# A two-layer graph network kernel: two small PSUM copies moved from VectorE to ScalarE, blocks copied out of PSUM two banks at a time, and one more one-hot tile made on ScalarE

## Chip, cores and metric

The kernel runs on one core of one Trainium2 chip. The metric is the device time of one execution in microseconds (us). The time before is 111.24 us, the median of three runs (110.83 to 111.32).

## The reference

`x` has 625 nodes of 256 features; `src` and `dst` hold 10,625 edges (`dst` sorted), and each edge has a weight. Two blocks follow each other, each a layer norm with ReLU, a graph network and a residual:

```python
h = jnp.maximum(_layernorm(x), 0.0)
# three edge convolutions: m = concat(h[dst], h[src] - h[dst]) @ W + b; segment mean over dst; relu
x = x + concat(h, h1, h2, h3) @ Wf + bf
h = jnp.maximum(_layernorm(x), 0.0)
# weighted adjacency: segment_sum(edge_weight * (h @ W)[src], dst) + bias; batch norm; relu
x = x + ...
```

The kernel turns the edge list into two dense 625 x 625 matrices once: `counts` (how many edges go from node s to node r) and the summed edge weights (`parts`, two half-precision parts of each weight). All later aggregation is dense matmul.

## The kernel before

The work of each engine is an order written out by hand; semaphores join the engines.

**The build (the first 41 us).** The edges are 85 tiles of 125. For tile t a source one-hot `src_hot[:, t % 36]` (125 edges x 626 nodes) is made by `source_tile(t)`: on VectorE by one compare (L591), on ScalarE by an Abs (`distance`, L948) and a Relu (L951). Which tiles ScalarE makes stands in `SCALAR_EARLY, SCALAR_NEXT, SCALAR_LATER`: tiles 0, 4, 22, 27, then 34 and 38 after row 0, 52 after row 1, 71 after row 2. VectorE makes the other 77 in ascending order, and between them the windows of destination one-hots (`plain_window` L580, `weighted_window` L587, one pair for each 17 tiles). A tile can be made when its slot in the ring of 36 is free.

The matrices are built as 5 x 5 blocks of 125 x 125, by rows r. TensorE multiplies, for each tile that touches row r and for each block s of 0 to 4, the source one-hot by the window, into PSUM bank s (`place`, L1286). Row 0 goes tile by tile through all blocks. Rows 1 to 4 go in two halves: first half of the tiles for s = 0 to 4, then the second half for s = 0 to 4 (11 placements a block in rows 1 to 3, 10 in row 4). So block s of a row is complete when its second half is done (`block_built`), and TensorE may only begin block s of the next row when ScalarE has copied it out: it waits for `parts_copied` at `NB * (r - 1) + s + 1`. ScalarE does this in `copy_block(r, s)`: one ACTIVATE for `counts` (125 elements per partition), one for `parts` (250).

ScalarE's list for the rows is: copies of row r, then the source tiles of `SCALAR_LATER[r]`, then for r = 1 a weight conversion, for r = 3 `h0_hi`, then the copies of row r + 1. In row 4, ahead of block 4, TensorE has one further matmul, `sum_counts(1)` (L1261), and the wait for block 4's copy sits on it. Behind block 4's first half it reads a flag into a register.

**The start.** TensorE turns edge indices and weights from rows to columns (banks "edges", "weights", "parts"; L1161, L1164, L1168). VectorE computes `rel` (L573) and copies two of those results out, `edge_cols` (L575, which every source tile reads) and `weight_parts` (L624, which every weighted window reads); ScalarE copies `parts_f`. TensorE then runs ten dummy matmuls (`keep_warm(10)`, L1154). When x has landed, VectorE makes the layer norm's statistics (`stats` L544, `moments`), ScalarE the square root (`rstd`, L936), VectorE `shift`, ScalarE `h` (L982), and TensorE transposes it (`turn_h0`, L1183) between the tiles of row 0 that `jobs` names.

**After the build** (from 40.8 us on) TensorE runs the dense matmuls of the layers (L1385, L1142 to L1144).

Of the kernel before, what the change touches and what calls it, by code (L numbers as in the profile page):

```python
# [28 lines left out]
F32 = mybir.dt.float32  # L29
# [6 lines left out]
ACT = mybir.ActivationFunctionType  # L36
AX = mybir.AxisListType

P = 128
# [5 lines left out]
NB = 5  # L45
BLK = NODES // NB
EP = 125
TILES = EDGES // EP
PER = TILES // NB
# [12 lines left out]
EPS = 1e-5  # L62

FULL = 112
SCALAR_EARLY, SCALAR_NEXT, SCALAR_LATER = (0, 4), (22, 27), {0: (34, 38), 1: (52,), 2: (71,)}
SCALAR_TILES = SCALAR_EARLY + SCALAR_NEXT + sum(SCALAR_LATER.values(), ())
DEV_AT, BAD_AT, VECS_AT, DIFF_AT = 5, 13, 26, 33
U_AT = (30, 38, 42)
# [86 lines left out]
def gnn_kernel(nc, x, src, dst, edge_weight, W0, b0, W1, b1, W2, b2, Wf, bf, W4, b4, gamma, beta, out):  # L155
    with ExitStack() as ctx:
        def psum(name, shape, dt):
            return ctx.enter_context(nc.psum_tensor(name, shape, dt))
# [115 lines left out]
        h4_rows = pre[0:BLK, 0:NB * D].rearrange("p (b d) -> p b d", b=NB)  # L274
        fence = ctx.enter_context(nc.sbuf_tensor("arena", [P, arena_top[0] + 32], U8))

        bank = [psum(f"bank{i}", [P, 512], F32) for i in range(8)]
        built4 = [bank[i][:, :].rearrange("p (k n) -> p k n", k=SLOW_KINDS) for i in range(NB)]
        built = [built4[i][:, 0:KINDS, :] for i in range(NB)]

# [235 lines left out]
        def _(dve):  # L516
# [36 lines left out]
            def scale_shift(blocks, ready):  # L553
# [18 lines left out]
            dve.wait_ge(padding_ready, 2)  # L572
            dve.tensor_tensor(rel[:, :, 0:PER], e2[:, 1, :].rearrange("p (c j) -> p c j", c=NB),  # L573
                              base_id[:, :, 0:PER], ALU.subtract).then_inc(rel_ready, 1)
            dve.tensor_copy(edge_cols[:, :, :], e2).then_inc(edge_cols_ready, 1)  # L575

            def plain_window(c):
                ids = pair_id[:, :, :].unsqueeze(1).to_broadcast([EP, PAIRS, WINDOW, 2])
# [10 lines left out]
            def source_tile(t):  # L589
                if t not in SCALAR_TILES:  # L590
                    dve.tensor_scalar(src_hot[:, t % RING, 0:IDS], node_id[:, 0:IDS], edge_cols[:, 0, t:t + 1], None,  # L591
                                      ALU.is_equal).then_inc(src_hot_vector, 1)
# [12 lines left out]
                                  ALU.subtract).then_inc(u_lo_ready, n)  # L605

            def deviations():
                dve.wait_ge(weight_cols_ready, 1)
                dve.scalar_tensor_tensor(out=dev[:, 1, :], in0=parts_f[:, 0, :], scalar=WEIGHT_SCALE, in1=p3[:, 2, :],
                                         op0=ALU.mult, op1=ALU.not_equal).then_inc(weight_parts_ready, 1)  # L610
                step.add(dve.scalar_tensor_tensor(out=dev[:, 0, :].rearrange("p (c j) -> p c j", c=NB), in0=rel[:, :, 0:PER],
                                                  scalar=-(WINDOW - 1) / 2, in1=window_scale[:, :, :], op0=ALU.add,
                                                  op1=ALU.mult))
                step.wait()
                dve.wait_ge(weight_parts_ready, 2)
                dve.tensor_reduce(dev_max[:, :], dev[:, :, :].rearrange("p v t -> p (v t)"), AX.X, ALU.max,
                                  apply_absolute_value=True).then_inc(dev_ready, 1)

            dve.wait_ge(rel_ready, 1)
            plain_window(0)  # L620
            groups.wait_filled(dve, "parts")
            p3 = groups.bank["parts"][0:EP, 0:3 * TILES].rearrange("p (v t) -> p v t", v=3)
            p2 = groups.bank["parts"][0:EP, 0:2 * TILES].rearrange("p (v c j) -> p c v j", v=2, c=NB)
            dve.tensor_copy(weight_parts[:, :, :, 0:PER], p2).then_inc(weight_parts_ready, 1)  # L624
            dve.wait_ge(weight_parts_ready, 1)
            weighted_window(0)
            dve.wait_ge(x_loaded, 32)
            for b in range(NB):
                moments_of(b)
            variances(range(NB))  # L630
            dve.wait_ge(edge_cols_ready, 1)
            source_tile(1)
            scale_shift(range(NB), norm_ready)
            for t in range(2, TILES):
                if t == DEV_AT:
                    deviations()
                if t == BAD_AT:
                    dve.wait_ge(dev_ready, 1)
                    dve.tensor_scalar(bad[:, :], dev_max[:, :], 0.5, None, ALU.is_gt).then_inc(bad_ready, 1)
                if t % PER == PER - 2 and t // PER + 1 < NB:  # L640
                    plain_window(t // PER + 1)
                    weighted_window(t // PER + 1)
                if t in U_AT:
                    blocks = U0_BLOCKS[U_AT.index(t)]
                    low_rows(("u", 0, blocks[0]), blocks[0], blocks[-1] + 1, len(blocks))
                if t == DIFF_AT:
                    difference(0)
                if t == FLAG_AT:
                    groups.wait_filled(dve, "dev")
                    dve.tensor_scalar(flag[:, :], groups.bank["dev"][0:1, 0:1], 0.5, None, ALU.is_gt).then_inc(flag_ready, 1)  # L650
                if t == VECS_AT:
                    dve.wait_ge(vecs_loaded, 16 * 6)
                if t >= RING:
                    dve.wait_ge(*last_half(t - RING))
                source_tile(t)
# [31 lines left out]
            with dve.If(general > 0):  # L687
                dve.wait_ge(block_built, NB * NB)
                dve.wait_ge(parts_copied, NB * NB)
                dve.memset(slow_hot[:, IDS:OH], 1.0)  # L690
                dve.memset(parts[:, :, :, 1, :], 0.0)
                for k in range(2):
                    dve.tensor_copy(weight_cols[:, :], parts_f[:, k, :]).then_inc(parts_ready, 1)
                    dve.wait_ge(parts_ready, 2 * k + 1)
# [222 lines left out]
        def _(act):  # L917
# [8 lines left out]
            nc.scalar.activation(root_table[:, :], ident[0:1, 0:1], ACT.Sqrt)  # L926
            act.wait_ge(edge_weights_loaded, 16)
            nc.scalar.activation(row_parts[:, 0, :], weight_rows[:, :], ACT.Copy, scale=WEIGHT_SCALE).then_inc(row_high_ready, 1)
            groups.wait_filled(act, "weights")
            copy(parts_f[:, 0, :], groups.bank["weights"][0:EP, 0:TILES]).then_inc(weight_cols_ready, 1)  # L930

            def root(o, variance):
# [59 lines left out]
            def copy_block(r, s):  # L992
# [8 lines left out]
                else:  # L1001
                    copy(to, block).then_inc(counts_copied, 1)
                nc.scalar.activation(parts[:, r, s, :, :], built[s][0:BLK, 1:KINDS, 0:BLK], ACT.Copy,  # L1003
                                     scale=1.0 / WEIGHT_SCALE).then_inc(parts_copied, 1)

            act.wait_ge(row_signs_ready, 1)
            for r in range(NB):
                for s in range(NB):
                    copy_block(r, s)
                    if r == 0 and s == 2:  # L1010
                        high_rows(("u", 0, 2), 2, 2)
                    if r == 0 and s == 4:
                        act.wait_ge(penalty_ready, 1)
                        high_rows(("u", 0, 4), 4)
                    if r == 1 and s >= NB - 2:
                        if s == NB - 2:
                            act.wait_ge(vecs_loaded, 16 * 6)
                        own_terms(0, (0,) if s == NB - 2 else (1, 2, 3))
                for t in SCALAR_LATER.get(r, ()):
                    if t >= RING:  # L1020
                        act.wait_ge(*last_half(t - RING))
                    source_tile(t)
                if r == 1:
                    act.wait_ge(raw_loaded[1], 16)
                    high_part(wb[1][0][:, :, :], raw[1][:, KF:2 * KF, :])
                if r == 3:
                    act.wait_ge(h0_t_ready, NB)
                    for f in range(KF):
                        copy(h0_hi[:, f, 0:NODES], h0_t[:, f, 0:NODES]).then_inc(h0_hi_ready, 1)
# [108 lines left out]
        def _(pe):  # L1138
# [31 lines left out]
            ins.then_inc(filled, 1)  # L1170
            pe.wait_ge(constants_ready, 3)
            pe.wait_ge(padding_ready, 1)
            keep_warm(10)

            def turn_dev():
                pe.wait_ge(bad_ready, 1)
# [84 lines left out]
                return pe.matmul(o[:, 0:e - a], degree_r[0:rows, :], part[0:rows, NB - 1, a:e], start=opens, stop=closes,  # L1261
                                 skip_group_check=True)

            jobs = {2: (0,), 4: (1,), 6: (2,), 9: (3, 4)}
            assert max(jobs) < len(window_pieces(0))
            made = [0, 0]

# [243 lines left out]
```

## Time and profile before

| | |
|---|---|
| time, median of 3 runs | 111.24 us (110.83 to 111.32) |
| the profiled execution's own time | 111.21 us |
| its span, first to last instruction | 109.4 us |
| TensorE busy | 98.6 us, 90% |
| VectorE busy | 87.9 us, 80% |
| ScalarE busy | 63.8 us, 58% |

How to read it: an engine's busy share is an average over stages with different limits, so the chain of waits and the single rows around a wait count for more than the shares. L591 is line 591 of the kernel before. The 1.8 us between span and time lie outside the instructions.

### The profile page before, as it was taken

Reading aid. Unit: us, or ns where it says so; the run is one execution under the profiler, and the core shown is the slowest. Engines: PE = TensorE matmul, PEld = TensorE weight load, DVE = VectorE, ACT = ScalarE, POOL = GpSimd, SP = SyncE. Lnnn points to the kernel's source line nnn. Section 1 sums busy time; section 2 is a strip of 40 time slices with the busy share of each in tenths; the row PEclk is TensorE's granted clock in tenths of the full one; section 3 lists DMA queues with packets and bytes.
Section 4 is the critical chain, followed back from the end, with each engine's and each line's share of the span. In section 5 each row is a group of like instructions: output and inputs, shape, how many; then the busy total and the mean of one; then the engine's idle time right before and its main releaser. Section 6 shows DMA issues by size and latency. Waiting matters only on the chain.

```text
span 109.4 us, 2712 instructions
## 1 busy us (share of the span) xinstructions
PE 98.6 (90%) x1050; PEld 91.8 (84%) x1050; DVE 87.9 (80%) x257; ACT 63.8 (58%) x154; POOL 20.8 (19%) x27
## 2 busy tenths in 40 slices
PE   0395999979999999999999999999999999999950
PEld 0333898867799989999999999999999999999840
DVE  2589999999999998999953599940999989808960
ACT  1595999998699989302858133557513153423540
POOL 7200000000000059100399920192000000000000
PEclk9999999999999999999999999999999999999999
DMA  1984930000030000000050200000000000000035
GB/s 28 260 186 93 328 115 0 0 6 3 3 99 0 6 0 9 6 0 3 0 192 13 88 0 0 6 0 0 0 6 0 0 0 0 0 0 6 0 76 158
DMA packets 7008, 4.63 MB, mean 42 GB/s; under 512 B 2175, under 2 KB 6994, under 8 KB 6994
## 3 DMA queue, kind: packets, MB, share of 16 engines
q1 hardware_dynamic: 6068, 3.68, 12.4%
q10 hardware_dynamic: 926, 0.75, 2.6%
q8 instruction: 10, 0.16, 0.6%
q14 instruction: 4, 0.03, 0.1%
HBM read 3.79 MB, written 0.64 MB: 40 GB/s over the span
## 4 chain that ended last, share of the span: by engine, by line
PE 72%; DVE 17%; DMA 5%; issue 1%; ACTq 1%; ACT 0%; DVEq 0%
PE bank L1385 14%; PE bank L1286 12%; PE bank L1142 12%; PE bank L1143 11%; PE bank L1144 11%; DVE src_hot L591 8%; DMA x_in<-in_x_dram 5%; PE bank L1216 4%; PE bank L1423 2%; PE bank L1363 2%; DVE stats L544 2%; DVE stats L864 1%; PE bank L1468 1%; DVE x_in L895 1%; DVE dst_hot L587 1%
## 5 line engine op out<-in xcount | busy, mean ns | idle before, releaser
L591 DVE TENSOR_SCALAR src_hot<-node_id,edge_cols 125x626 f16<-125x626 f16 x77 | 23.6, 379 | 0.0
L1286 PE MATMUL bank<-dst_hot,src_hot 125*128 125x84 f16 (+6 forms) x505 | 20.1, 195 | 1.3 <-DVE src_hot L591 1.1
L1286 PEld LDWEIGHTS bank<-dst_hot,src_hot 125*128 125x128 f16 x505 | 18.8, 98 | 2.8 <-DVE src_hot L591 1.8
L1385 PE MATMUL bank<-counts,u_lo 125*128 125x312 f32 (+3 forms) x60 | 16.7, 308 | 0.0
L1068 ACT ACTIVATE h_hi<-pre 128x312 fp32r<-128x312 f32 (+1 forms) x12 | 5.6, 466 | 16.4 <-DVE pre L757 16.4
L1385 PE MATMUL bank<-counts,u_hi 125*128 125x312 f32 (+3 forms) x48 | 14.0, 307 | 0.0
L1143 PE MATMUL bank<-wf_hi,h_lo 128*125 128x256 f32 x40 | 11.3, 281 | 0.0
L1142 PE MATMUL bank<-wf_hi,h_hi 128*125 128x256 f32 x40 | 11.3, 281 | 0.0
L1144 PE MATMUL bank<-wf_lo,h_hi 128*125 128x256 f32 x40 | 11.2, 281 | 0.0
L1385 PEld LDWEIGHTS bank<-counts,u_lo 125*128 125x128 f32 (+1 forms) x60 | 11.0, 189 | 0.0
L1003 ACT ACTIVATE parts<-bank 125x250 f32<-125x250 f32 x25 | 10.2, 411 | 0.0
L496 POOL TENSOR_TENSOR h_lo<-h_t,h_hi 128x625 fp32r<-128x625 f32 x2 | 3.0, 1529 | 35.9 <-DVE src_hot L591 35.9
L490 POOL TENSOR_TENSOR parts<-parts 125x625 f32<-125x625 f32 x5 | 6.4, 1299 | 16.8 <-DVE wd_lo L660 9.6
L773 DVE TENSOR_TENSOR weights_lo<-bank,weights_hi 125x500 fp32r<-125x500 f32 (+1 forms) x7 | 3.9, 615 | 6.6 <-ACT weights_hi L922 6.6
L1385 PEld LDWEIGHTS bank<-counts,u_hi 125*128 125x128 f32 (+1 forms) x48 | 9.0, 188 | 0.0
L964 ACT ACTIVATE own<-bank,vecs 128x312 f32<-128x312 f32 (+1 forms) x12 | 6.3, 523 | 4.4 <-PE bank L1144 3.1
L757 DVE TENSOR_TENSOR pre<-pre,own 128x312 f32<-128x312 f32 (+1 forms) x12 | 7.2, 603 | 0.4
L1144 PEld LDWEIGHTS bank<-wf_lo,h_hi 128*125 128x125 f32 x40 | 7.4, 186 | 0.0
L1143 PEld LDWEIGHTS bank<-wf_hi,h_lo 128*125 128x125 f32 x40 | 7.4, 186 | 0.0
L1142 PEld LDWEIGHTS bank<-wf_hi,h_hi 128*125 128x125 f32 x40 | 7.4, 186 | 0.0
L753 DVE TENSOR_TENSOR pre<-bank,inv_count 128x312 f32<-128x312 f32 (+1 forms) x12 | 5.7, 477 | 1.3 <-PE bank L1385 1.3
L948 ACT ACTIVATE distance<-node_id,edge_cols 125x626 f16<-125x626 f16 x8 | 6.6, 830 | 0.1
(144 smaller groups left out, 250.0 us busy)
## 6 DMA issues: line engine op xcount, KB each, us to landing
raw<-in_L_gnn_W_dram SPq DMA_DIRECT2D x3, 512.0 KB, 6.6
x_in<-in_x_dram ACTq DMA_DIRECT2D x1, 560.0 KB
raw<-in_L_gnn_Wf_dram SPq DMA_DIRECT2D x1, 512.0 KB, 3.7
out_dram<-x_in SPq DMA_DIRECT2D x2, 168.0 KB
wf<-in_L_gnn_Wf_dram SPq DMA_DIRECT2D x1, 256.0 KB, 7.6
raw<-in_L_gnn_Wf_dram SPq DMA_DIRECT2D x1, 256.0 KB, 2.7
raw<-in_L_gnn_W_dram SPq DMA_DIRECT2D x1, 256.0 KB, 2.7
out_dram<-x_in SPq DMA_DIRECT2D x2, 112.0 KB
```

The costliest lines, as they stand in the source:

```text
L490: pool.tensor_tensor(part[:, :, 0, :], part[:, :, 0, :], part[:, :, 1, :], ALU.add).then_inc(weights_summed, 1)
L591: dve.tensor_scalar(src_hot[:, t % RING, 0:IDS], node_id[:, 0:IDS], edge_cols[:, 0, t:t + 1], None, ALU.is_equal).then_inc(src_hot_vector, 1)
L753: dve.tensor_tensor(pre_t[:, f, a:e], groups.bank[("z", l, q)][:, 0:e - a], inv_count[:, a:e], ALU.mult).then_inc(z_read, 1)
L757: dve.tensor_tensor(pre_t[:, f, a:e], pre_t[:, f, a:e], own[:, f, a:e], ALU.add).then_inc(z_ready, 1)
L948: nc.scalar.activation(distance[:, :], node_id[:, 0:IDS], ACT.Abs, bias=edge_cols[:, 0, t:t + 1], scale=-1.0).then_inc(distance_ready, 1)
L964: nc.scalar.activation(own[:, f, a:e], groups.bank[("own", l, q)][:, 0:e - a], ACT.Identity, bias=vecs[:, KF * l + f:KF * l + f + 1]).then ...
L1003: nc.scalar.activation(parts[:, r, s, :, :], built[s][0:BLK, 1:KINDS, 0:BLK], ACT.Copy, scale=1.0 / WEIGHT_SCALE).then_inc(parts_copied, 1)
L1142: pe.matmul(o, lh, rh, start=start, stop=False)
L1143: pe.matmul(o, ll, rh, start=False, stop=False)
L1144: return pe.matmul(o, lh, rl, start=False, stop=stop)
L1286: return pe.matmul(built[s][:, :, n0:n0 + n], src_hot[:, t % RING, BLK * s:BLK * s + P], dst_hot[:, c, :, j // 2, c0:c0 + n, j % 2], start ...
L1385: ins = pe.matmul(bank[KF * h + f][:, 0:e - a], u[0:n, k, P * f:P * (f + 1)], counts[0:n, k, a:e], start=False, stop=(k == NB - 1 and u is ...
```

## The change

It has five parts. VectorE's copies of `edge_cols` and `weight_parts` go to ScalarE, ahead of `parts_f`; in their place VectorE makes source tiles 1 and 2 ahead of the statistics and tile 3 where tile 1 was. In rows 0 to 3, blocks 0 and 1 are copied out together, and blocks 2 and 3, by `copy_pair`: one ACTIVATE for both `counts` (250 elements) and one for both `parts` (500), which wait until the second of the two blocks is complete; the eight banks become one PSUM tensor for that. Source tile 69 goes from VectorE to ScalarE, which makes it after row 2's copies and ahead of tile 71. `high_rows(("u", 0, 2))` moves behind block 3. The dummy matmuls are nine, and the first transpose of h stands ahead of tile 3, not of tile 2. A `memset` in the branch for other inputs, which these inputs don't enter, is split.

```diff
-SCALAR_EARLY, SCALAR_NEXT, SCALAR_LATER = (0, 4), (22, 27), {0: (34, 38), 1: (52,), 2: (71,)}
+SCALAR_EARLY, SCALAR_NEXT, SCALAR_LATER = (0, 4), (22, 27), {0: (34, 38), 1: (52,), 2: (69, 71)}
...
-        bank = [psum(f"bank{i}", [P, 512], F32) for i in range(8)]
+        all_banks = psum("all_banks", [P, 8 * 512], F32)
+        bank = [all_banks[:, 512 * i:512 * (i + 1)] for i in range(8)]
+        built_pairs = all_banks[:, :].rearrange("p (b k n) -> p b k n", b=8, k=SLOW_KINDS)
...
-            dve.tensor_copy(edge_cols[:, :, :], e2).then_inc(edge_cols_ready, 1)
...
             def deviations():
+                groups.wait_filled(dve, "parts")
...
             plain_window(0)
-            groups.wait_filled(dve, "parts")
             p3 = groups.bank["parts"][0:EP, 0:3 * TILES].rearrange("p (v t) -> p v t", v=3)
-            p2 = groups.bank["parts"][0:EP, 0:2 * TILES].rearrange("p (v c j) -> p c v j", v=2, c=NB)
-            dve.tensor_copy(weight_parts[:, :, :, 0:PER], p2).then_inc(weight_parts_ready, 1)
             dve.wait_ge(weight_parts_ready, 1)
             weighted_window(0)
+            dve.wait_ge(edge_cols_ready, 1)
+            source_tile(1)
+            source_tile(2)
             dve.wait_ge(x_loaded, 32)
             for b in range(NB):
                 moments_of(b)
             variances(range(NB))
-            dve.wait_ge(edge_cols_ready, 1)
-            source_tile(1)
+            source_tile(3)
             scale_shift(range(NB), norm_ready)
-            for t in range(2, TILES):
+            for t in range(4, TILES):
...
-            groups.wait_filled(act, "weights")
+            act.wait_ge(rel_ready, 1)
+            groups.wait_filled(act, "edges")
+            copy(edge_cols[:, :, :],
+                 groups.bank["edges"][0:EP, 0:2 * TILES].rearrange("p (v t) -> p v t", v=2)).then_inc(edge_cols_ready, 1)
+            groups.wait_filled(act, "parts")
+            act.wait_ge(padding_ready, 1)
+            copy(weight_parts[:, :, :, 0:PER],
+                 groups.bank["parts"][0:EP, 0:2 * TILES].rearrange("p (v c j) -> p c v j", v=2, c=NB)).then_inc(weight_parts_ready, 1)
             copy(parts_f[:, 0, :], groups.bank["weights"][0:EP, 0:TILES]).then_inc(weight_cols_ready, 1)
...
+            def copy_pair(r, s):
+
+                act.wait_ge(block_built, NB * r + s + 2)
+                copy(counts[0:BLK, s:s + 2, BLK * r:BLK * (r + 1)],
+                     built_pairs[0:BLK, s:s + 2, 0, 0:BLK]).then_inc(counts_copied, 2)
+                nc.scalar.activation(parts[:, r, s:s + 2, :, :], built_pairs[0:BLK, s:s + 2, 1:KINDS, 0:BLK], ACT.Copy,
+                                     scale=1.0 / WEIGHT_SCALE).then_inc(parts_copied, 2)
...
-                    copy_block(r, s)
-                    if r == 0 and s == 2:
+                    if r < NB - 1 and s < NB - 1:
+                        if s % 2:
+                            copy_pair(r, s - 1)
+                    else:
+                        copy_block(r, s)
+                    if r == 0 and s == 3:
                         high_rows(("u", 0, 2), 2, 2)
...
-            keep_warm(10)
+            keep_warm(9)
...
-            jobs = {2: (0,), 4: (1,), 6: (2,), 9: (3, 4)}
+            jobs = {3: (0,), 4: (1,), 6: (2,), 9: (3, 4)}
```

VectorE's instructions at the start, before, from `rel` to `dev`, with the semaphores that each waits for (a trailing x2 is a count):

```order
L573 TENSOR_TENSOR rel<-bank,base_id 125x5x17 [waits padding_ready,constants_ready,filled]
L575 COPY edge_cols<-bank 125x170
L580 TENSOR_TENSOR dst_hot<-pair_id,rel 125x504 [waits rel_ready]
L624 CAST weight_parts<-bank 125x10x17 [waits filled]
L587 TENSOR_TENSOR dst_hot<-dst_hot,weight_parts 125x1008 [waits window_ready,weight_parts_ready]
L544 BN_STATS stats<-x_in 125x6 [waits x_loaded]
...
L591 TENSOR_SCALAR src_hot<-node_id,edge_cols 125x626 [waits edge_cols_ready]
L558 RECIPROCAL rstd<-rstd 125x5 [waits std_ready]
L560 SCALAR_TENSOR_TENSOR shift<-moments,rstd 125x5 [waits vector_steps]
L591 TENSOR_SCALAR src_hot<-node_id,edge_cols 125x626 x2
L609 SCALAR_TENSOR_TENSOR dev<-parts_f,bank 125x85 [waits weight_cols_ready]
```

The same place after the change:

```order
L575 TENSOR_TENSOR rel<-all_banks,base_id 125x5x17 [waits padding_ready,constants_ready,filled]
L581 TENSOR_TENSOR dst_hot<-pair_id,rel 125x504 [waits rel_ready]
L588 TENSOR_TENSOR dst_hot<-dst_hot,weight_parts 125x1008 [waits window_ready,weight_parts_ready]
L592 TENSOR_SCALAR src_hot<-node_id,edge_cols 125x626 [waits edge_cols_ready]
L592 TENSOR_SCALAR src_hot<-node_id,edge_cols 125x626
L546 BN_STATS stats<-x_in 125x6 [waits x_loaded]
...
L592 TENSOR_SCALAR src_hot<-node_id,edge_cols 125x626
L560 RECIPROCAL rstd<-rstd 125x5 [waits std_ready]
L562 SCALAR_TENSOR_TENSOR shift<-moments,rstd 125x5 [waits vector_steps]
L611 SCALAR_TENSOR_TENSOR dev<-parts_f,all_banks 125x85 [waits weight_cols_ready,filled]
```

The two copies are gone; source tiles 1 and 2 stand ahead of the statistics, tile 3 takes the place of tile 1, and `dev` follows `shift` directly. (The rest of the `stats` and `moments` rows, the same in both, is left out.)

ScalarE's instructions from the copy of row 2's block 2 to row 3's block 1, before:

```order
L922 ACTIVATE counts<-bank 125x125
L1003 ACTIVATE parts<-bank 125x250
L922 ACTIVATE counts<-bank 125x125
L1003 ACTIVATE parts<-bank 125x250
L999 ACTIVATE counts<-bank,edgeless_row,row_sign 128x125
L1003 ACTIVATE parts<-bank 125x250
L948 ACTIVATE distance<-node_id,edge_cols 125x626
L951 ACTIVATE src_hot<-distance 125x626
L922 ACTIVATE counts<-bank 125x125
L1003 ACTIVATE parts<-bank 125x250
L922 ACTIVATE counts<-bank 125x125
L1003 ACTIVATE parts<-bank 125x250
```

And after the change, from the copy of row 2's blocks 2 and 3 to that of row 3's blocks 2 and 3:

```order
L924 ACTIVATE counts<-all_banks 125x2x125
L1020 ACTIVATE parts<-all_banks 125x500
L1008 ACTIVATE counts<-all_banks,edgeless_row,row_sign 128x125
L1012 ACTIVATE parts<-all_banks 125x250
L957 ACTIVATE distance<-node_id,edge_cols 125x626
L960 ACTIVATE src_hot<-distance 125x626
L957 ACTIVATE distance<-node_id,edge_cols 125x626
L960 ACTIVATE src_hot<-distance 125x626
L924 ACTIVATE counts<-all_banks 125x2x125
L1020 ACTIVATE parts<-all_banks 125x500
L924 ACTIVATE counts<-all_banks 125x2x125
L1020 ACTIVATE parts<-all_banks 125x500
```

Two copies of 125 and two of 250 elements have become one of 250 (2x125) and one of 500, and behind block 4 (L1008 and L1012 are its copy) a second pair `distance`, `src_hot` stands ahead of row 3's first copy: tile 69, then tile 71.

## Rows read from the trace of the kernel before

**Rows 1.** The page's head and the chain: start us, us, what.

```profile
span 109.4 us, 2712 instructions
...
22.91 1.78 PE bank L1286 x45
...
39.00 0.42 PE bank L1286 x9
39.45 1.33 PE bank L1286 x41
```

**Rows 2.** Timeline, VectorE: start us, us, engine, line, operation, count, [idle before <- releaser].

```profile
6.02 0.68 DVE L587 TENSOR_TENSOR dst_hot<-dst_hot,weight_parts 125x1008 f16<-125x1008 f16 x1
...
7.13 1.73 DVE L544 BATCH_NORM_STATS2 stats<-x_in 125x6 f32<-125x256 f32 x5 [0.43 <-DMA x_in<-in_x_dram]
...
9.19 0.35 DVE L591 TENSOR_SCALAR src_hot<-node_id,edge_cols 125x626 f16<-125x626 f16 x1
9.95 0.67 DVE L591 TENSOR_SCALAR src_hot<-node_id,edge_cols 125x626 f16<-125x626 f16 x2
```

**Rows 3.** Timeline, the start on TensorE and ScalarE.

```profile
4.95 0.60 PE L1168 MATMUL bank<-ident_h,row_parts 85*125 85x85 f16 x4
...
9.31 0.30 ACT L936 ACTIVATE rstd<-moments,eps 125x5 f32<-125x5 f32 x1 [0.69 <-DVE moments L550]
...
10.72 0.43 PE L1183 MATMUL bank<-ident,h 125*128 125x125 f32 x2 [0.79 <-ACT h L982]
```

**Rows 4.** Timeline, TensorE in row 1, around the wait for tiles 32 to 35.

```profile
21.27 0.66 PE L1286 MATMUL bank<-dst_hot,src_hot 125*128 125x84 f16 x7
22.61 0.53 PE L1286 MATMUL bank<-dst_hot,src_hot 125*128 125x54 f16 x4 [0.68 <-DVE src_hot L591]
```

**Rows 5.** Timeline, ScalarE in rows 0 and 1.

```profile
17.09 0.58 ACT L922 ACTIVATE u_hi<-bank 125x512 fp32r<-125x512 f32 x1
17.56 0.27 ACT L922 ACTIVATE counts<-bank 125x125 fp32r<-125x125 f32 x1
17.72 0.38 ACT L1003 ACTIVATE parts<-bank 125x250 f32<-125x250 f32 x1
...
20.63 0.85 ACT L948 ACTIVATE distance<-node_id,edge_cols 125x626 f16<-125x626 f16 x1
...
22.34 0.82 ACT L948 ACTIVATE distance<-node_id,edge_cols 125x626 f16<-125x626 f16 x1
...
23.82 0.26 ACT L922 ACTIVATE counts<-bank 125x125 fp32r<-125x125 f32 x1
```

**Rows 6.** Timeline, ScalarE from row 2's block 4 to row 3's block 0.

```profile
33.10 0.52 ACT L999 ACTIVATE counts<-bank,edgeless_row,row_sign 128x125 fp32r<-128x125 f32 x1
33.44 0.45 ACT L1003 ACTIVATE parts<-bank 125x250 f32<-125x250 f32 x1
33.70 0.89 ACT L948 ACTIVATE distance<-node_id,edge_cols 125x626 f16<-125x626 f16 x1
34.62 0.72 ACT L951 ACTIVATE src_hot<-distance 125x626 f16<-125x626 f16 x1
...
35.57 0.27 ACT L922 ACTIVATE counts<-bank 125x125 fp32r<-125x125 f32 x1 [0.22 <-PE bank L1286]
```

**Rows 7.** Timeline, TensorE in rows 2 to 4 (35.35 is tile 69's first placement).

```profile
32.81 0.36 PE L1261 MATMUL bank<-counts,degree_r 128*128 128x250 f32 x1
...
35.35 0.18 PE L1286 MATMUL bank<-dst_hot,src_hot 125*128 125x9 f16 x1
...
37.01 0.34 PE L1286 MATMUL bank<-dst_hot,src_hot 125*128 125x30 f16 x5
...
38.23 0.36 PE L1261 MATMUL bank<-counts,degree_r 128*128 128x250 f32 x1
```

**Rows 8.** Timeline, VectorE: tiles 69 (second of the first row) and 84 (second of the last).

```profile
34.62 0.67 DVE L591 TENSOR_SCALAR src_hot<-node_id,edge_cols 125x626 f16<-125x626 f16 x2
...
38.73 0.67 DVE L591 TENSOR_SCALAR src_hot<-node_id,edge_cols 125x626 f16<-125x626 f16 x2
```

More of the change, by code:

```diff
@@ L690, in _ @@
                 dve.memset(slow_hot[:, IDS:OH], 1.0)
-                dve.memset(parts[:, :, :, 1, :], 0.0)
+                for r in range(NB):
+                    dve.memset(parts[:, r, :, 1, :], 0.0)
                 for k in range(2):
```

## The prediction

> **What bounds the kernel now.** I read the chain of waits first, then the timeline around each wait that TensorE has in the build. From 22.91 us on the chain is nearly all TensorE [rows 1], and after 40.8 us it doesn't wait for another engine for more than some hundredths. Ahead of that VectorE makes the one-hot tiles without a pause from 7.13 us on, where x lands [rows 2]. TensorE catches up with it once, in row 1: seven placements begin from 21.27 on at 0.04 us each, then tile 32 comes at 21.72, tile 33 at 22.61, and tile 35 behind them [rows 4]. Without waits the step behind tile 35 would begin at about 21.62; it begins at 22.95 (of the 45 placements that start from 22.91 on [rows 1], the second). So TensorE loses 1.33 us there, all of it to VectorE. Two later waits are small. Tile 69 is ready on VectorE at 34.62 + 0.67 = 35.29 and placed at 35.35 [rows 7, 8], where TensorE could have taken it at 35.18: 0.17 us. Tile 84 is ready at 38.73 + 0.67 = 39.40 [rows 8]; nine placements from 39.00 on need 9 x 0.03 = 0.27 us and the next stands at 39.45 [rows 1]: 0.18 us.
>
> What I need is where VectorE gains, and how late ScalarE may be. The reader is to see in rows 6 that ScalarE idles only 0.22 us ahead of row 3's first copy, which then waits for the block itself. Before the row-4 work that needs this copy there is more room: the copy is out at 35.57 + 0.41 = 35.98 (one block's pair of copies, 17.56 to 17.56 + 0.41, from 0.16 for the first and about 0.26 for the second), and TensorE's second placement of row 4 stands at 37.01 [rows 5 to 7], the first 0.03 earlier at 36.98. Slack: 1.0 us.
>
> **The front.** VectorE loses two copies, and has 0.43 us idle ahead of 7.13 [rows 2]. A tile costs it 0.67 - 0.38 = 0.29 us of its queue (two end 0.67 after the first begins, one lasts 0.38 [rows 2]; 0.09 overlap). After the change the weighted window waits for ScalarE's `weight_parts`, which waits for TensorE's bank "parts", full at 4.95 + 0.60 = 5.55 [rows 3]. With 0.05 us from engine to engine (tile 84 above: 39.40 to 39.45) and 0.30 for a copy of 170 elements (0.27 for 125, 0.38 for 250 [rows 5]), it is out at 5.90. The window begins at 5.95 instead of 6.02, and takes 0.68 - 0.09 of the queue. Tiles 1 and 2 follow, to 6.54 + 0.58 = 7.12, just as x lands. The statistics aren't late, tile 3 sits where tile 1 sat (9.19), and what stood at 9.95 as tiles 2 and 3 is gone: everything behind is 2 x 0.29 = **0.58 us** earlier. ScalarE starts its own tiles 0.5 us later, and had 0.69 us idle ahead of the root at 9.31 [rows 3]: covered, by 0.19 us. If that cover were gone, each tenth would come off the 0.58.
>
> TensorE in row 0 is held by ScalarE's h at 10.72 [rows 3] and then by its own matmuls until tile 32, so neither `keep_warm(9)` nor the moved transpose counts. The 0.58 us fit into the 1.33 us of row 1. Tile 34 is ScalarE's: begun at 20.63 [rows 5], ready 1.65 later, and 0.2 us earlier with the cheaper row-0 copies, at 22.08. Tile 35, VectorE's, comes at 22.3 and decides. **TensorE gains 0.58 at row 1.** ScalarE's next steps (own terms, tile 52) follow TensorE's results, so up to row 2 all shifts together. Below I use the clock of before; 0.58 is subtracted at the end.
>
> **Pairs.** The trace has no copy across two banks. Lower bound: a 500-element copy is nearest to the 512-element `u_hi`, which takes 0.58 and lets the next begin 17.56 - 17.09 = 0.47 later [rows 5]; 250 elements cost 0.26. A pair: 0.26 + 0.47 = 0.73 us, against 2 x 0.41 = 0.82. Upper bound: no saving, 0.83. I take 0.73, since the number of elements sets these rows, and a saving of about 0.05 us for each instruction that falls away. The Trainium skill (ScalarE: Activation LUTs, What ACT_TABLE_LOAD costs) states 186 ns and 0.833 ns per element for such an ACTIVATE, with about 93 ns overlapped, so it would give 0.09 us for each instruction removed, 0.19 for a pair. By that the sum at the end would be 0.25 us lower; the rows of this trace show half of it.
>
> But a pair waits for its second block. Row 2's block 3 is complete, by its last placement, 0.42 us ahead of 32.81 [rows 7] (block 4's 11 placements, at (37.01 - 35.39) / 4 = 0.40 for a block), and ScalarE starts on a block 0.22 us behind its last placement (35.35 to 35.57 [rows 6, 7]): second pair from 32.61 to 33.34. Block 4's copy stood at 33.10, so ScalarE is **0.24 us later** at the source tiles, 33.94 for 33.70.
>
> **Tile 69 on ScalarE.** It is ready 34.62 + 0.72 - 33.70 = 1.65 us after its start [rows 6], at 35.59, placed at 35.64. VectorE's was placed at 35.35. TensorE is **0.29 later**. VectorE in turn is 0.29 ahead, so the 0.18 us at tile 84 disappears. Taken alone these nearly cancel.
>
> **What is late next.** Behind tile 69 comes tile 71: 22.34 - 20.63 = 1.71 us from one `distance` to the next, and 23.82 - 22.34 = 1.48 from the second to the first copy [rows 5]. Row 3's first pair begins at 33.94 + 1.71 + 1.48 = 37.13, where a copy stood at 35.57. It is out at 37.13 + 0.26 + 0.58 = 37.97, seen by TensorE at 38.03. TensorE wants to begin row 4 at 36.98 + 0.29 = 37.27: it waits 0.76 us. Queued behind are the whole of row 4 and all sums. Blocks 1 to 3 need 0.32 us each, the copies 0.73 for two, so ScalarE stays behind: row 3's block 4 starts at 37.13 + 1.46 = 38.59 and is out 0.34 + 0.45 later (as 33.10 and 33.44 [rows 6]), at 39.38. TensorE's `sum_counts(1)`, which waits for it, runs at 39.44 and not at 38.23 [rows 7]: **1.21 us late**. Row 4's own copies are ScalarE's usual distance behind TensorE and add nothing.
>
> **Sum.** 1.21 - 0.18 (tile 84) - 0.03 (part of the flag read ahead of 39.00 passes during the wait) = 1.00 late, less 0.58: **+0.42 us**. The profiled execution's own time is 111.21, which gives 111.63. It is 0.03 under the median of the runs, so I say 111.65 against 111.24. Everything behind 40.8 us is TensorE's own work and shifts as one.
>
> A measurement of this kernel can tell about 0.5%, 0.56 us, from no change: 110.68 and 111.80.
>
> **Rivals.**
> - *The deeper stall (slower).* The same mechanism, with the pair at its upper bound: 0.1 us on the second pair of row 2 and 0.2 on the two of row 3, +0.3. Or `weight_parts` is later than 5.90 by two tenths, the tiles run past 7.12 and x's statistics wait: +0.2. From +0.14 on over my sum it counts as slower. It gives 111.85 to 112.2. For it: nothing in rows shows a two-bank read. Against: the copies in rows 5 go by elements alone. 0.25.
> - *The gain is kept (faster).* ScalarE is not late for row 4. It must then reach row 3's first pair by 36.4, 0.7 us earlier than I have it; the 0.58 and the 0.18 remain, less a few hundredths at tile 69: -0.7, or 110.5. For it: the 1.0 us of slack. Against: the added tile alone costs 1.7, and of ScalarE's idle time only 0.22 lies in this stretch [rows 6]. Halfway, with ScalarE 0.4 earlier (a cheaper tile, the skill's price of an instruction): 111.0 to 111.3, no change. Together 0.27: 0.15 for the first, 0.12 for the second.
> - *TensorE's clock.* It now idles from about 9.1 to 10.72, 1.6 us, where before a gap of 0.8 [rows 3] left it at its upper level (placements every 0.04 us behind it). Should it fall to 1.2 GHz, the 0.04 us placements and the projections between 12.7 and 21.5 double for a time; the slack of 1.33 - 0.58 = 0.75 us is used up after as much extra time, and each further microsecond counts: 112.5 or more. 0.05.
>
> The forecast itself has 0.43 (111.3 to 111.85). Faster takes the 0.15 and a little of its neighbours: 0.17. Slower takes the rival's 0.25, the clock, and the forecast's upper end near 111.80: 0.33. Same: 0.50. The range from 110.8 to 112.2 leaves out the full gain and the clock. The forecast's own range is 111.3 to 111.85.
>
> **What would show it.** Right: tile 5 on VectorE at 10.6 and not 11.2; TensorE behind tile 35 at about 22.4; a wait for tile 69 on ScalarE; ScalarE's first pair of row 3 around 36.55 in real time (37.13 - 0.58); a wait of TensorE of about 0.8 us at row 4's first placement, with ScalarE's `parts` as releaser, and a smaller one at L1261. A pair at 0.73 us. Wrong: no wait at row 4 (then the gain is kept), statistics later than 7.13, or placements at 0.07 us in row 0.

## The result: 112.11 us, 1.0% slower than before

The changed kernel takes 112.11 us (median of six runs, 111.85 to 112.33), the kernel before 111.0 in the same comparison (110.83 to 111.32). The ratio is 1.0105, with a 95% interval of 1.0085 to 1.0125. The profiled execution took 112.27 us, with a span of 110.4. My forecast of +0.42 started from 111.24, the median of three runs; beside six runs the kernel before is 0.24 lower, so my time of 111.65 is 0.46 us too low, and my difference 0.69.

The chain of waits of the changed kernel, from row 1 to the first sums (start us, us, what):

```profile
21.97 0.31 DVE src_hot L592
...
22.32 0.28 PE all_banks L1307 x2
...
31.58 0.38 ACT counts L924
...
33.84 0.71 ACT distance L957
...
34.58 0.73 ACT src_hot L960
35.31 0.04 issue
35.36 1.39 PE all_banks L1307 x34
...
36.88 0.36 ACT counts L924
37.24 0.49 ACT parts L1020
37.73 0.04 issue
37.77 1.56 PE all_banks L1307 x36
39.33 0.18 PE all_banks L1282
39.52 0.34 PE all_banks L1307 x9
39.85 0.20 issue
40.05 1.58 PE all_banks L1307 x50
```

Before, this stretch was TensorE's alone but for a few hundredths, as in these two lines of the chain of before:

```profile
33.17 2.16 PE bank L1286 x60
35.35 3.06 PE bank L1286 x81
```

Now it goes through ScalarE from 31.58 on: row 2's pairs, tile 69, a short piece of TensorE, then row 3's first pair. The timeline of ScalarE in the same execution answers to [rows 6]:

```profile
32.37 0.38 ACT L924 ACTIVATE counts<-all_banks 125x250 fp32r<-125x250 f32 x1
32.64 0.58 ACT L1020 ACTIVATE parts<-all_banks 125x500 f32<-125x500 f32 x1
33.11 0.46 ACT L1008 ACTIVATE counts<-all_banks,edgeless_row,row_sign 128x125 fp32r<-128x125 f32 x1
33.45 0.39 ACT L1012 ACTIVATE parts<-all_banks 125x250 f32<-125x250 f32 x1
33.71 0.83 ACT L957 ACTIVATE distance<-node_id,edge_cols 125x626 f16<-125x626 f16 x1
34.58 0.73 ACT L960 ACTIVATE src_hot<-distance 125x626 f16<-125x626 f16 x1
35.40 0.82 ACT L957 ACTIVATE distance<-node_id,edge_cols 125x626 f16<-125x626 f16 x1
36.25 0.72 ACT L960 ACTIVATE src_hot<-distance 125x626 f16<-125x626 f16 x1
36.88 0.36 ACT L924 ACTIVATE counts<-all_banks 125x250 fp32r<-125x250 f32 x1
37.14 0.58 ACT L1020 ACTIVATE parts<-all_banks 125x500 f32<-125x500 f32 x1
37.60 0.38 ACT L924 ACTIVATE counts<-all_banks 125x250 fp32r<-125x250 f32 x1
...
38.67 0.41 ACT L1012 ACTIVATE parts<-all_banks 125x250 f32<-125x250 f32 x1
```

A pair takes 37.60 - 36.88 = 0.72 us. Two tiles, 33.71 to 36.88, take 3.17, and row 3's first copy out is at 37.14 + 0.58 = 37.72. TensorE there answers to [rows 7]:

```profile
35.36 1.77 PE L1307 MATMUL all_banks<-dst_hot,src_hot 125*128 125x9 f16 x45 [0.31 <-ACT src_hot L960]
37.77 1.56 PE L1307 MATMUL all_banks<-dst_hot,src_hot 125*128 125x9 f16 x36 [0.65 <-ACT parts L1020]
39.16 0.36 PE L1282 MATMUL all_banks<-counts,degree_r 128*128 128x250 f32 x1
39.36 0.49 PE L1307 MATMUL all_banks<-dst_hot,src_hot 125*128 125x9 f16 x9
40.05 1.58 PE L1307 MATMUL all_banks<-dst_hot,src_hot 125*128 125x60 f16 x50 [0.20 <-issue]
```

The wait for tile 69 and that for row 3's copies both name ScalarE. The idle figures count only where the array stood empty; from start to start, row 4 begins 0.79 us later than TensorE would have. And the front (VectorE's timeline) answers to [rows 2]:

```profile
5.22 0.25 DVE L575 TENSOR_TENSOR rel<-all_banks,base_id 125x85 f16<-125x85 f32 x1 [0.40 <-PE all_banks L1182]
...
6.24 0.68 DVE L588 TENSOR_TENSOR dst_hot<-dst_hot,weight_parts 125x1008 f16<-125x1008 f16 x1 [0.32 <-ACT weight_parts L924]
6.84 0.67 DVE L592 TENSOR_SCALAR src_hot<-node_id,edge_cols 125x626 f16<-125x626 f16 x2
7.43 1.72 DVE L546 BATCH_NORM_STATS2 stats<-x_in 125x6 f32<-125x256 f32 x5
```

The statistics begin at 7.43 with no idle time ahead of them, while x had landed at 6.68 in this execution. They wait for the two source tiles, not for x.

### The profile page after: what moved, and what is told of

It is laid out like the page before. It is cut to its first block, busy times and chain, and to the rows that moved or that the text cites. A ratio compares the mean times of both kernels' runs of the same rounds, so it can differ in the third digit from the quotient of the medians.

```text
span 110.4 us, 2707 instructions
## 1 busy us (share of the span) xinstructions
PE 99.2 (90%) x1049; PEld 92.1 (83%) x1049; DVE 87.2 (79%) x254; ACT 65.0 (59%) x142; POOL 20.8 (19%) x27
## 2 busy tenths in 40 slices
DMA packets 7009, 4.63 MB, mean 42 GB/s; under 512 B 2175, under 2 KB 6994, under 8 KB 6994
## 4 chain that ended last, share of the span: by engine, by line
PE 69%; DVE 18%; ACT 4%; DMA 3%; issue 2%; DVEq 0%; SPq 0%; ACTq 0%
PE all_banks L1406 14%; PE all_banks L1163 12%; PE all_banks L1165 11%; PE all_banks L1164 11%; PE all_banks L1307 9%; DVE src_hot L592 8%; PE all_banks L1237 4%; DMA edge_rows_i<-in_dst_dram 3%; PE all_banks L1444 2%; PE all_banks L1384 2%; DVE stats L546 1%; DVE dst_hot L588 1%; DVE stats L866 1%; PE all_banks L1489 1%; ACT counts L924 1%
## 5 line engine op out<-in xcount | busy, mean ns | idle before, releaser
L1307 PEld LDWEIGHTS all_banks<-dst_hot,src_hot 125*128 125x128 f16 x505 | 19.1, 98 | 3.1 <-issue 0.9
L1307 PE MATMUL all_banks<-dst_hot,src_hot 125*128 125x84 f16 (+6 forms) x505 | 20.2, 196 | 1.5 <-ACT parts L1020 0.6
L1406 PE MATMUL all_banks<-counts,u_lo 125*128 125x312 f32 (+3 forms) x60 | 16.8, 310 | 0.0
L1406 PE MATMUL all_banks<-counts,u_hi 125*128 125x312 f32 (+3 forms) x48 | 14.0, 307 | 0.0
L1163 PE MATMUL all_banks<-wf_hi,h_hi 128*125 128x256 f32 x40 | 11.3, 282 | 0.0
L1164 PE MATMUL all_banks<-wf_hi,h_lo 128*125 128x256 f32 x40 | 11.2, 281 | 0.0
L1165 PE MATMUL all_banks<-wf_lo,h_hi 128*125 128x256 f32 x40 | 11.2, 281 | 0.0
L1406 PEld LDWEIGHTS all_banks<-counts,u_lo 125*128 125x128 f32 (+1 forms) x60 | 11.0, 189 | 0.1
L1406 PEld LDWEIGHTS all_banks<-counts,u_hi 125*128 125x128 f32 (+1 forms) x48 | 9.0, 188 | 0.0
L1165 PEld LDWEIGHTS all_banks<-wf_lo,h_hi 128*125 128x125 f32 x40 | 7.4, 186 | 0.0
```

Of the source, the lines that this page charges most:

```text
L1163: pe.matmul(o, lh, rh, start=start, stop=False)
L1164: pe.matmul(o, ll, rh, start=False, stop=False)
L1165: return pe.matmul(o, lh, rl, start=False, stop=stop)
L1307: return pe.matmul(built[s][:, :, n0:n0 + n], src_hot[:, t % RING, BLK * s:BLK * s + P], dst_hot[:, c, :, j // 2, c0:c0 + n, j % 2], start ...
L1406: ins = pe.matmul(bank[KF * h + f][:, 0:e - a], u[0:n, k, P * f:P * (f + 1)], counts[0:n, k, a:e], start=False, stop=(k == NB - 1 and u is ...
```

## The experiments

All are compared with the kernel before on the same chip. Its median was 110.98 us beside e1 to e4, 110.96 beside e5 to e8 and 110.9 beside e9 to e11. "The front" is the part of the change that touches the start: the two copies on ScalarE, source tiles 1 to 3 earlier, nine dummies and the later transpose.

**e1: tile 69 back on VectorE.**

```diff
-... {0: (34, 38), 1: (52,), 2: (69, 71)}
+... {0: (34, 38), 1: (52,), 2: (71,)}
```

> The changed kernel with tile 69 back on VectorE; front and pairs stay. My theory (two source tiles in a row on ScalarE make row 3's copies late, and TensorE waits for them): TensorE's wait at row 4's first placement (0.8 us) and the lateness at sum_counts(1) go, the 0.18 us at tile 84 come back, the front's gain of 0.3 to 0.6 us stays. 110.4 to 110.7 us, about 1.4 us under the changed kernel. Rival (the pairs are the cost, since they wait for their second block): still 111.5 or more, with a wait for the releaser of a pair in rows 3 or 4.

Measured: 110.9 us, ratio 0.9996 (0.9982 to 1.001). 1.2 us under the changed kernel, so tile 69 on ScalarE is the loss. The time is 0.2 over my upper figure: the front's gain is smaller than I had it. In its profile row 4 begins at 36.36 behind row 3 without a pause, but TensorE still waits 0.13 for the second pair of row 3, and row 4's second half begins 0.47 behind the last placement of the first, where it was 0.27.

**e2: single blocks again, tile 69 stays.**

```diff
-                    if r < NB - 1 and s < NB - 1:
-                        if s % 2:
-                            copy_pair(r, s - 1)
-                    else:
-                        copy_block(r, s)
+                    copy_block(r, s)
```

> The changed kernel with each block copied by itself again; front and tile 69 stay. My theory: ScalarE begins tile 69 0.24 us earlier, but five single copies in row 3 take 0.2 us longer than two pairs and one, so block 4 of row 3 is out at the same time within 0.1 us: 112.0 to 112.15 us, and the wait at row 4's first placement falls from 0.8 to about 0.3 us with more waits behind it. Rival (pairs are the cost): 111.0 or less.

Measured: 111.88 us, ratio 1.0084 (1.0067 to 1.0101). The pairs aren't the main loss; without them 0.2 of the 1.1 us are gone. The edit leaves `high_rows` of u behind block 3. The chain of this kernel:

```profile
36.52 0.16 ACT counts L924
36.68 0.27 ACT parts L1012
...
38.26 0.33 ACT counts L1008
38.59 0.28 ACT parts L1012
38.87 0.04 issue
38.91 0.38 PE all_banks L1278
```

All five copies of row 3 stand in the chain one behind the other, until block 4 lets TensorE into `sum_counts(1)` (L1278 here). TensorE waits 0.46 us at row 4's first placement (start to start, less the 0.04 of a placement), 0.11 at each of the next three blocks and 0.26 at `sum_counts(1)`.

**e3: the kernel before with tile 69 on ScalarE, nothing else.**

> The kernel before with tile 69 on ScalarE as the only edit. My theory: tile 69 is placed at about 35.4 us as before, row 3's block 4 is out 1.16 us later, the wait at tile 84 (0.18) falls away, the flag read costs 0.13 more: 1.0 to 1.15 us slower than before, 112.0 to 112.2. Rival (tile 69 alone is covered by ScalarE's 1.0 us of slack): 111.0 to 111.3.

Measured: 112.1 us, ratio 1.0092 (1.0077 to 1.0108). One number in one tuple brings the whole 1.1 us. Its profile shows waits of 0.46 us at row 4's first placement, 0.11 at each of the next three blocks and 0.27 at `sum_counts(1)`, as e2 does. The two kernels differ in the front, and e2 is 0.22 us lower by the medians (0.1 by the ratios).

**e4: the front alone** (pairs off as in e2, tile 69 as in e1, `high_rows` of u back behind block 2).

> The front alone (two copies on ScalarE, source tiles 1 to 3 earlier, nine dummies, the later transpose); single blocks, tile 69 on VectorE. My theory: row 1's wait for tiles 33 to 35 is 0.3 to 0.6 us shorter and nothing gives it back: 110.4 to 110.7 us. Where the edge indices land as late as in the profile after, 0.3; where as in the profile before, 0.58. Rival (the front shift is given back at the late placements, which VectorE or ScalarE bound): 110.9 to 111.1.

Measured: 110.88 us, ratio 0.9996 (0.9979 to 1.0013), and two of its twelve runs at 111.7. The gain is 0.1, below my 0.3 to 0.6. The time is nearly the rival's, but its mechanism, a gain given back at the late placements, is not what e6 shows below. The profiled execution took 111.68. Its TensorE timeline in row 0:

```profile
12.90 0.73 PE L1303 MATMUL all_banks<-dst_hot,src_hot 125*128 125x60 f16 x10
13.44 1.74 PE L1222 MATMUL all_banks<-raw,h_t 128*125 128x256 f32 x5
```

The projections of u (L1222) begin every 0.43 us, where they begin every 0.216 in the profiles of before and after: half the clock, 1.2 GHz, up to 14.3 us.

**e5: the pairs alone, on the kernel before** (the one PSUM tensor, `copy_pair`, and `high_rows` behind block 3, as in the diff of the change).

> The kernel before with the block pairs as the only edit. My theory: a pair takes 0.73 us against 0.82, but it waits for its second block; in row 3 the second pair comes out about 0.3 us later than the single copy of block 2 did, TensorE waits 0.1 us in row 4, and its queue runs dry over the flag read (gap 0.4 to 0.5 instead of 0.27): 0.1 to 0.35 us slower than before, 111.1 to 111.3. Rival (pairs are cheaper copies and nothing else): 110.8 to 111.0, with the gap at the flag read as before.

Measured: 111.1 us, ratio 1.0015 (1.000 to 1.003): +0.15 us, the low end. Waits: 0.12 us for row 3's second pair, and 0.40 from start to start at the flag read.

**e6: the front alone, with ten dummies and the old place of the first transpose.**

```diff
-            keep_warm(9)
+            keep_warm(10)
-            jobs = {3: (0,), 4: (1,), 6: (2,), 9: (3, 4)}
+            jobs = {2: (0,), 4: (1,), 6: (2,), 9: (3, 4)}
```

> The front alone, with ten dummy matmuls and the first transpose ahead of tile 2 again. In the profile of the front alone the granted clock reached its upper level only at 14.3 us, against 8.1 in the profile before, and two of its twelve runs took 111.7. Theory A (nine dummies and the longer pause behind them let the clock come late in some executions): the runs at 111.4 to 111.7 go, and the median falls to 110.7 to 110.85. Theory B (the moment at which the clock comes up is by chance, whatever the dummies): median 110.8 to 111.0 and a late run now and then.

Measured: 110.78 us, ratio 0.9988 (0.9978 to 0.9998), all twelve runs between 110.59 and 110.89. That speaks for A, and so do the 75 runs of the kernel before beside these experiments, all with ten dummies, none above 111.29. It isn't settled: of the kernels with nine dummies, e1, e4 and e9 had one, two and two runs out of twelve at 111.45 to 112.05, but e7 none in twelve, and the changed kernel and e2 none in six that stand out. The edit also moved the transpose, so the dummies aren't tested by themselves.

The late placements give nothing back here: from the step behind tile 35 to the first sums TensorE takes 17.87 us, in the second profile of before (e8) 17.88. In the profile the first sums begin 0.39 us earlier than in e8's (40.23, not 40.62), and over all runs the span is 0.29 shorter on average (108.83, not 109.12). The time is only 0.18 lower, because it is 1.93 us longer than the span on average, and 1.81 in the kernel before beside it. The same difference is 1.93 to 1.97 in e4, e7 and e10, and 1.80 to 1.83 in the kernel before, the changed kernel, e1, e2, e3, e5, e9 and e11. So these four kernels, e6 among them, lose 0.1 us or a little more outside their instructions. No run shows why.

**e7: the front alone, the weight difference behind tile 35, one ScalarE copy later.**

```diff
-DEV_AT, BAD_AT, VECS_AT, DIFF_AT = 5, 13, 26, 33
+DEV_AT, BAD_AT, VECS_AT, DIFF_AT = 5, 13, 26, 36
...
-                    if r == 0 and s == 4:
-                        act.wait_ge(penalty_ready, 1)
-                        high_rows(("u", 0, 4), 4)
...
+                    if t == 34:
+                        act.wait_ge(penalty_ready, 1)
+                        high_rows(("u", 0, 4), 4)
```

> The front alone, with the weight difference (0.6 us of VectorE) behind tile 35 and not ahead of tile 33, and on ScalarE the 256-element copy of u block 4 behind tile 34 and not ahead of it. Theory: what is left of TensorE's wait in row 1 (about 0.7 us, for tiles 33, 34 and 35) shrinks until tile 34 of ScalarE binds it: 0.4 to 0.5 us less than the front alone, 110.4 to 110.5. Rival (VectorE bounds TensorE again at tiles 69 and 84, which gives it back): 110.8 or more.

Measured: 110.8 us, ratio 0.9989 (0.9979 to 0.9999). The rival holds. TensorE stands behind tile 35 at 22.05, 0.3 earlier than in e6, but it places tile 69 at 34.75, where e6 does at 34.77: the chain of this kernel goes through VectorE until tile 69:

```profile
33.44 1.27 DVE src_hot L592 x4
34.71 0.05 issue
34.75 3.06 PE all_banks L1303 x81
```

**e8: the kernel before, a second profile.**

> The kernel before, unchanged, for a second profile. Theory: x lands between 6.7 and 7.0 us and not at 7.10 as in the first profile, VectorE's statistics begin right behind it and not at 7.12, and TensorE stands behind tile 35 0.1 to 0.4 us earlier than at 22.95; time about 110.9. If x lands at 7.1 again, the front's small gain needs another reason.

Measured: 110.97 us, one run. VectorE's timeline, and the chain in row 1:

```profile
6.13 0.68 DVE L587 TENSOR_TENSOR dst_hot<-dst_hot,weight_parts 125x1008 f16<-125x1008 f16 x1
6.92 0.43 DVE L544 BATCH_NORM_STATS2 stats<-x_in 125x6 f32<-125x256 f32 x1
```

```profile
22.41 0.28 PE bank L1286 x2
```

x landed at 6.89, the statistics began at 6.92, not at 7.13, and tile 33 was placed at 22.41, not 22.61; TensorE stood behind tile 35 at 22.74. The first profile was an execution with a late x.

**e9: tile 69 on ScalarE and tile 71 on VectorE.**

```diff
-... {0: (34, 38), 1: (52,), 2: (69, 71)}
+... {0: (34, 38), 1: (52,), 2: (69,)}
```

> The changed kernel with tile 69 on ScalarE and tile 71 back on VectorE: one source tile between row 2's and row 3's copies. My theory (the second tile in a row makes row 3's copies late): TensorE waits 0.4 to 0.5 us for tile 69, as in the changed kernel, but not at row 4's first placement; what it costs over tile 71 alone is 0.1 to 0.3 us: 111.0 to 111.2. Rival (tile 69 being needed early is the whole cost): 111.8 or more.

Measured: 110.9 us, ratio 1.0016 (0.9991 to 1.0041). The wait for tile 69 is there, 0.46 us, and row 4 begins without one, 0.03 us behind the placement before it. Over e1 it costs 0.2 us at most: the first sums begin at 40.56 in this profile and at 40.34 in e1's, and both medians are 110.9. The second tile in a row costs 1.1 us against the kernel before beside each (112.11 - 111.0, where e9 stands at 110.9 - 110.9).

**e10: e7 with ten dummies and the old transpose** (the edits of e7 and e6).

> The kernel of e7 (the front, the weight difference behind tile 35) with ten dummies and the transposes of h where they were before. Theory: e7 gave its 0.3 us at tile 35 back at tiles 68, 69 and 84, which VectorE bounds, and the dummies only keep late clocks away: 110.7 to 110.8 us, 0.2 under before.

Measured: 110.73 us, ratio 0.9985 (0.9972 to 0.9998), twelve runs between 110.62 and 110.86. TensorE's waits for tiles 68, 69 and 84 are in its profile, 0.18, 0.26 and 0.20 us.

**e11: one more tile on ScalarE, where ScalarE waits for TensorE** (on e10).

```diff
-... {0: (34, 38), 1: (52,), 2: (71,)}
+... {0: (34, 38), 1: (52, 54), 2: (71,)}
...
-                        own_terms(0, (0,) if s == NB - 2 else (1, 2, 3))
+                        own_terms(0, (0,) if s == NB - 2 else (1,))
+                        if s == NB - 1:
+                            act.wait_ge(*last_half(52 - RING))
+                            source_tile(52)
+                            own_terms(0, (2, 3))
...
+                    if t == 52:
+                        continue
```

> The kernel of e10, with one more source tile on ScalarE where ScalarE waits for TensorE: tile 52 stands between the own terms of row 1 (gaps of 0.5 us each in the trace before), and tile 54 takes its old place. Theory: ScalarE comes to row 2's and row 3's copies at most 0.4 us later, inside their slack of 0.5 to 1.0, so no wait at row 4; VectorE is 0.29 us ahead and the waits for tiles 68, 69 and 84 (0.2, 0.25, 0.19) shrink: 110.4 to 110.5 us. Rival (any tile more on ScalarE makes row 3's copies late): 111.0 or more with a wait for parts at row 4.

Measured: 110.27 us, ratio 0.9944 (0.9927 to 0.996), six runs between 110.15 and 110.41: 0.6 us under the kernel before, faster than both kernels. Its ScalarE timeline:

```profile
26.63 0.91 ACT L957 ACTIVATE distance<-node_id,edge_cols 125x626 f16<-125x626 f16 x1
...
28.20 0.92 ACT L973 ACTIVATE own<-all_banks,vecs 128x314 f32<-128x314 f32 x2
29.01 0.82 ACT L957 ACTIVATE distance<-node_id,edge_cols 125x626 f16<-125x626 f16 x1
...
33.26 0.90 ACT L957 ACTIVATE distance<-node_id,edge_cols 125x626 f16<-125x626 f16 x1
...
34.81 0.26 ACT L924 ACTIVATE counts<-all_banks 125x125 fp32r<-125x125 f32 x1
```

Tile 52 fills the time in which ScalarE waited for the own terms, tile 54 follows, and row 3's first copy begins at 34.81, where it began at 35.57 in the kernel before. TensorE has no wait at row 4. The tile costs ScalarE nothing that TensorE waits for. The time is 0.46 us under e10's, more than the 0.29 by which the first sums begin earlier (39.91, not 40.20): e11 is also free of e10's extra 0.13 us outside the span.

## Why the prediction was right about row 4 and wrong about the front

I forecast +0.42 us and got +1.11. The place, the engine and the wait of the loss were as the prediction had them. The 112.11 us lie outside the forecast's own 111.3 to 111.85, and inside its outer range (to 112.2) only near the end. To compare step by step, I take each time from the placement behind tile 35 on (22.95 before, 22.65 after), so that the front drops out:

| step | predicted | measured |
|---|---|---|
| TensorE behind tile 35, earlier by | 0.58 | 0.30 |
| a pair of blocks | 0.73 | 0.72 |
| tile 69 placed later by | 0.29 | 0.29 |
| row 4 begins later by | 1.05 | 1.09 |
| `sum_counts(1)` later by | 1.21 | 1.21 |
| row 4's second half later by | 1.18 | 1.34 |
| first sums later by | 1.00 | 1.14 |

**Right: what is late next.** The slack of 1.0 us ahead of row 4 was less than a second tile's 1.7, and the copies behind it pass the lateness on to block 4. e3 shows that this edit alone costs 1.1 us, e1 that taking it back returns 1.2, e9 that it is the second tile in the row and not the early need of tile 69. That tile 69's wait and tile 84's nearly cancel held within 0.2 us (e9 and e1), though e1 has no wait at tile 84 for it to cancel.

**Right: the pair by its elements.** 0.26 and 0.46 us stand in the trace, so the saving is 0.05 us for each instruction that falls away. The Trainium skill's price (ScalarE: Activation LUTs, What ACT_TABLE_LOAD costs), 0.09 for each, is not borne out for these copies; the measurement decides. It would have moved the sum the wrong way. The pairs as a whole, cheaper copies and longer waits together, cost 0.15 us on their own (e5, with an interval that reaches from 0 to 0.3).

**Wrong: the front, 0.58.** This is the step that failed, the one that says "The statistics aren't late". It took x's landing from one execution, 7.10 us, as if it were fixed. In eleven of the other twelve profiles x lands between 6.68 and 7.00, and in e6's at 6.30. What follows the statistics was right, as these profiles show (us):

| profile | statistics begin | TensorE behind tile 35 | between |
|---|---|---|---|
| before | 7.13 | 22.95 | 15.82 |
| e8 (before again) | 6.92 | 22.74 | 15.82 |
| e5 (old front) | 7.02 | 22.84 | 15.82 |
| e3 (old front) | 7.24 | 23.05 | 15.81 |
| e1 (new front) | 7.11 | 22.33 | 15.22 |
| e9 (new front) | 7.11 | 22.34 | 15.23 |
| after | 7.43 | 22.65 | 15.22 |

The two tiles are worth 0.6 us from the statistics on, as forecast. But when the statistics begin has changed. With the old front they follow x (6.92, 7.02), and only in e3, where the indices land at 4.63, the window before them. With the two tiles ahead they begin at 7.10 or 7.11 in the profiles of e1, e4, e6, e7, e9, e10 and e11, as I had it, though x is there by then, and later where the edge indices land late: at 7.22 in e2 and at 7.43 in the profile after (indices at 4.31 and not 4.01). That is my own sign of being wrong, statistics later than 7.13. So the front trades two tiles for statistics that are 0.1 to 0.5 later than in e5 and e8, and makes them wait for the edges and not for x. With early indices TensorE is behind tile 35 at 22.33 (e1), 0.62 before the first profile but only 0.41 before the second; in the profile after it is 22.74 - 22.65 = 0.09. In the time, the front is worth 0.1 (e4, with nine dummies) to 0.2 us (e6; e2 against e3); in e4 and e6 another 0.1 is lost outside the span. With 0.1 to 0.2 in place of 0.58 my own sum gives +0.8 to +0.9.

**Too small: what follows `sum_counts(1)`.** I let 0.03 of the flag read pass during the wait; instead the gap ahead of row 4's second half grew from 0.27 to 0.40, which makes the 1.00 a 1.14. With that, +0.94 to +1.04 of the +1.11 is found. The chain after calls the end of the gap "issue", with no releaser. In the program the flag read and the check for the next source tile stand between the two halves; that tile, 75, was made at 36.8 us in the kernel before, two microseconds ahead. The gap is 0.25 to 0.30 in before, e4, e6, e7, e8 and e10, and 0.39 to 0.47 in after, e1, e2, e3, e5, e9 and e11. A wait of TensorE just ahead would explain most, but e11 has none at row 4's blocks. Why it grows stays open.

**The rivals.** The gain isn't kept. The deeper stall was the nearest in time. Its first way didn't come, as the pair was at its lower bound. Its second did in the profile after: `weight_parts` was out at 6.21, not at 5.90, and the statistics waited for the tiles. That was the late landing of the indices in this execution; in e1 `weight_parts` is out at 5.88. The clock didn't fall from its upper level in the profile after; there it came up late, at 10.4 us instead of 8.1, while TensorE had nothing urgent to do. In e4's profile a still later rise (14.3 us) cost: TensorE stood behind tile 35 at 23.57, 1.2 us later than in e1, with the same start of the statistics.

## What to carry to other kernels

Before a piece of work goes to a second engine, find the next thing on that engine's list that a third one waits for, and compare the slack there with the piece, not the engine's busy share: ScalarE was idle 40% of the time and had 1.0 us of room at this place. The same kind of tile cost nothing when it stood in a gap in which ScalarE waited (e11). A gain that rests on when a transfer lands needs more than one profile: a landing varies by some tenths from run to run (x between 6.30 and 7.10 here), and work placed ahead of it throws the gain of an early landing away.

## What the runs showed of the hardware

TensorE's clock came up to its upper level between 7.8 and 14.3 us in the thirteen profiles of these kernels, and the number of dummies doesn't sort them (7.8 in e9 and 14.3 in e4, both with nine). Up to 11.6 (e3) it cost nothing that shows in row 1: from the statistics to the step behind tile 35 it is 15.81 or 15.82 us with the old front, whether the clock rises at 8.1 or at 11.6. e4's profiled execution, with 14.3, took 111.68 us where the kernel's median is 110.88. The other late runs of the kernels with nine dummies (e1, e4, e9) have no profile, so that the clock is their cause isn't shown. None of the thirty runs of e6, e10 and e11, with ten, is late.

A copy on ScalarE can read two neighbouring PSUM banks in one instruction: 250 elements out of two banks take 0.26 us and 500 take 0.46, start to start, as their number of elements alone would make them (0.47 for 512 of one bank).

Where TensorE reads a flag into a register in the middle of its placements, they pause for 0.25 to 0.47 us from start to start, though the flag itself is ready almost 7 us earlier (VectorE writes it at about 31.8, and the pause begins at 38.73 in the kernel before). No run leaves the read out, so the pause is put down to it by its place alone.
